# Graph convolution and mixture of experts: first-layer expert weights loaded slot by slot from DRAM, gate products all on VectorE

**Trace summary.** One profiled execution on the slowest core, in us unless ns is written; L12 is line 12 of the kernel. 1 busy time (PEld: TensorE's weight loads), 2 busy tenths in 40 slices (PEclk: granted clock), 3 DMA queues, 4 the chain that ended last, 5 costly groups with the idle time before them and its releaser, 6 DMA issues.

```text
span 576.2 us, 13083 instructions
## 1 busy us (share of the span) xinstructions
PE 465.9 (81%) x3793; PEld 448.6 (78%) x3793; DVE 432.9 (75%) x1819; ACT 327.0 (57%) x902; POOL 358.7 (62%) x354
## 2 busy tenths in 40 slices
PE   2768999999998898988868889999998889888000
PEld 2668989999898888888757878999998888788000
DVE  4575796989898897877585785445479899889775
ACT  3133446453645436664445556677788888888433
POOL 2374645464544468777776377767777777377770
PEclk9797999999999989798987999999999999999555
DMA  7798887888789783666826245666856777586641
GB/s 197 251 315 265 285 257 268 267 279 262 274 260 307 219 301 131 233 201 199 240 98 207 79 143 161 179 180 168 228 157 182 219 212 210 158 225 174 176 127 42
DMA packets 127572, 120.04 MB, mean 208 GB/s; under 512 B 8432, under 2 KB 111120, under 8 KB 127376
## 3 DMA queue, kind: packets, MB, share of 16 engines
q1 hardware_dynamic: 117568, 101.73, 56.8%
q0 software_dynamic: 8192, 16.79, 10.3%
q10 hardware_dynamic: 1744, 0.69, 0.7%
HBM read 69.37 MB, written 41.94 MB: 193 GB/s over the span
## 4 chain that ended last, share of the span: by engine, by line
PE 34%; DVE 28%; issue 12%; DMA 10%; ACT 9%; POOL 4%; SPq 1%; DVEq 1%; POOLq 0%; ACTq 0%
PE AG L712 11%; DMA adj_st<-in_adj 7%; PE AG L538 6%; PE AG L731 6%; POOL gath L480 4%; DVE vv L1112 4%; DVE st L1055 3%; PE TR L697 3%; PE GP L731 2%; ACT xn L797 2%; DVE sm L1103 2%; PE TR L731 2%; DVE mm_ L1128 2%; ACT hid L980 2%; DVE ysb L1407 2%
## 5 line engine op out<-in xcount | busy, mean ns | idle before, releaser
L470 POOL DMA_INDIRECT expert_inputs<-xhat,pos x128 | 125.8, 983 | 53.1 <-issue 38.6
L480 POOL DMA_INDIRECT gath<-expert_outputs,pos x128 | 126.0, 984 | 49.3 <-issue 47.3
L712 PE MATMUL AG<-w2b,hid 128*128 x768 | 122.5, 283 | 10.8 <-DVE ysb L1407 7.3
L712 PEld LDWEIGHTS AG<-w2b,hid 128*128 128x128 f32 x768 | 102.3, 194 | 15.6 <-issue 15.0
L538 PE MATMUL AG<-zp,mask_even 128*128 128x258 f32 (+1 forms) x512 | 80.7, 302 | 10.1 <-DVE vv L1112 6.1
L980 ACT ACTIVATE hid<-AG,wc 128x128 f32<-128x128 f32 x224 | 70.2, 369 | 30.8 <-PE AG L731 30.7
L1407 DVE TENSOR_TENSOR ysb<-AG,w2b 128x128 f32<-128x128 f32 x192 | 54.6, 284 | 42.1 <-PE AG L712 40.9
L538 PE MATMUL AG<-zp,mask_odd 128*128 128x258 f32 (+1 forms) x512 | 80.5, 302 | 5.9 <-DVE vv L1112 3.7
L731 PE MATMUL AG<-xsT,wc 128*128 128x128 f32 x448 | 71.4, 283 | 15.2 <-ACT hid L980 9.9
L835 ACT ACTIVATE ee<-vv,neg 128x256 f32<-128x256 f32 x64 | 32.6, 509 | 81.0 <-DVE vv L1112 80.1
L538 PEld LDWEIGHTS AG<-zp,mask_even 128*128 128x128 f32 x512 | 68.5, 199 | 12.3 <-issue 11.0
(11 more groups left out here) (153 smaller groups left out, 945.9 us busy)
## 6 DMA issues: line engine op xcount, KB each, us to landing
adj_st<-in_adj SPq DMA_DIRECT2D x32, 1024.0 KB, 7.2
expert_inputs<-zero SPq DMA_DIRECT2D x48, 256.0 KB, 8.0
xs<-expert_inputs SPq DMA_DIRECT2D x48, 256.0 KB
expert_outputs<-ysb SPq DMA_DIRECT2D x48, 256.0 KB
xhat<-in_x SPq DMA_DIRECT2D x8, 512.0 KB, 8.2
residual<-x1b SPq DMA_DIRECT2D x8, 512.0 KB, 4.5
xhat<-xn SPq DMA_DIRECT2D x8, 512.0 KB
out<-h SPq DMA_DIRECT2D x16, 256.0 KB, 4.0
```

Source lines behind the costliest of these rows:

```text
L470: pool.indirect_dma_start(xs_d[g][:, :], bass.IndirectOffsetOnAxis(ap=pos[:, b, k, t:t + 1], axis=0), xhat2[:, b * T + t, :], None).then_i ...
L480: pool.indirect_dma_start(gath[c % 4][:, t * KSEL + k, :], None, y_d[g][:, :], bass.IndirectOffsetOnAxis(ap=pos[:, n // T, k, n % T:n % T ...
L712: m = nc.tensor.matmul(YB[r % 2][:, 0:H], hid[:, r % 4, half, :], w2b2[:, bass.ds(e, 1), half * H:(half + 1) * H] .rearrange("p o c -> p ( ...
```

**Old kernel.**

| what | value |
|---|---|
| time, median of 3 | 580.97 us (577.82 to 582.04) |
| profiled execution | 577.94 us, span 576.2 us |
| PE / DVE / ACT / POOL busy | 465.9 / 432.9 / 327.0 / 358.7 us |
| DMA moved | 120.04 MB, mean 208 GB/s |
| copies to `wc` on DVE | 195, 59.4 us in all |
| gathers on POOL | 128, 126.0 us in all |

**Computes.**

```python
def ffn(x, gate_w, gate_b, w1, b1, w2, b2, gamma, beta):      # E=16, H=128, F=256, K=2
    topk_vals, topk_idx = top_k(x @ gate_w + gate_b, 2)
    topk_w = softmax(topk_vals)
    h = relu(einsum('bsh,ehf->bsef', x, w1) + b1)
    expert_out = einsum('bsef,efh->bseh', h, w2) + b2
    sel = take_along_axis(expert_out, topk_idx[:, :, :, None], axis=2)
    y = x + sum(topk_w[..., None] * sel, axis=2)
    return layernorm(y) * gamma + beta
x = x + gnn(layernorm(x), adj == 1)
x = x + ffn(layernorm(x), ...)
```

**Patch.**

`w1b1` and the copies go. `wc` gets 16 buffers, and SyncE loads each slot's w1 (128 KB) from DRAM, 12 slots ahead, by an address that it reads from the map of experts. ScalarE takes the relu's bias from `b1c` at the slot's expert. ScalarE's gate products go; VectorE does the second four as four instructions with gate and sum in one, in place of one sum over the quad. SyncE's order of transfers within an oct is rewritten slot by slot.

```diff
-        w1b1 = sb("w1b1", [P, E, WCOLS])
+        wc = sb("wc", [P, NWC, F])                      # NWC = 2 * OCT
...
+            def w1_load(s, e):
+                wait(sp, pe_up, s - NWC + 1)
+                sp.dma_start(wc[:, s % NWC, :], w1_d[bass.ds(e, 1), :, :].rearrange("e h f -> (e h) f"))\
+                    .then_inc(wc_in[s % NWC], 16)
...
-            sp.dma_start(w1b1[:, :, 0:F], w1_d.rearrange("e h f -> h e f")).then_inc(w1_in, 16)
+            sp.wait_ge(dve_tiles, 1)
+            of_next = list(experts_of(0, WLEAD))          # WLEAD = 12
+            for q in range(WLEAD):
+                w1_load(q, of_next[q])
...
+            def oct_io(o):
...
+                for r in range(OCT):
+                    s = o * OCT + r
+                    if s + WLEAD < O0[NG] * OCT:
+                        w1_load(s + WLEAD, of_next[o % 2 * OCT + r])
+                    if r == 2 and o > 0:
+                        y_store(2 * o - 1, max(k for k in range(NG) if O0[k] <= o - 1), 1)
+                    if r == 2:
+                        if 2 * o + 3 < 2 * O0[NG]:
+                            xs_load(2 * o + 3, max(k for k in range(NG) if O0[k] <= o + 1), 1)
+                    if r == 6:
+                        y_store(2 * o, g, 0)
+                        if o + 2 in O0[1:NG]:
+                            arrived(O0.index(o + 2))
+                        if o + 2 < O0[NG]:
+                            xs_load(2 * o + 4, max(k for k in range(NG) if O0[k] <= o + 2), 0)
+                    if r == 7 and o >= C0 + 2:
+                        out_store(o - C0 - 2, o % 2)
+                        x1_load(o - C0)
...
-                    pe.wait_ge(dve_wc, s + 1)
+                    pe.wait_ge(wc_in[s % NWC], 16 * (s // NWC + 1))
...
-                                                 ACT.Relu, bias=wc[:, r, B1C + half:B1C + half + 1])
+                                                 ACT.Relu, bias=b1c[:, bass.ds(e, 1), half:half + 1]
+                                                 .rearrange("p o c -> p (o c)"))
...
-                    if o >= C0 and r in GATED:
-                        gated(o - C0, GATED[r])
...
-                dve.wait_ge(act_gated, c + 1)
+                dve.wait_ge(gathered[c % 4], (c // 4 + 1) * 16 * QT * KSEL)
...
-                V.tensor_tensor(y, y, y2[:, :, 1, :], ALU.add).then_inc(dve_gath, 1)
+                for t in range(QT):
+                    n = c * QT + t
+                    m = V.scalar_tensor_tensor(y[:, t, :], y2[:, t, 1, :], gates[:, n, 1:2], y[:, t, :],
+                                               ALU.mult, ALU.add)
+                m.then_inc(dve_gath, 1)
...
-                    copy_weights(s + AHEAD, r + AHEAD, ex[EPAD + AHEAD + r])
```

More of the change, by code:

```diff
@@ L42, in gnn_moe_kernel @@
     CT = O0[NG] - C0
-    B1C, B2C = F, FH * H
-    WCOLS = F + FH
+    B2C = FH * H
+    NWC = 2 * OCT
     PW = N // PAIRS
@@ L149, in gnn_moe_kernel @@
         with ExitStack() as graph_phase:
-            graph_phase.enter_context(nc.sbuf_tensor("below_adj_st", [P, E * WCOLS - 2 * T * PW], f32))
             adj_st = graph_phase.enter_context(nc.sbuf_tensor("adj_st", [P, 2, T, PW], i32))
@@ L154, in gnn_moe_kernel @@
             mask[1] = graph_phase.enter_context(nc.sbuf_tensor("mask_odd", [P, T, T, P], f32r))
-        w1b1 = sb("w1b1", [P, E, WCOLS])
+        wc = sb("wc", [P, NWC, F])
         w2b2 = sb("w2b2", [P, E, FH * H + H])
-        wc = sb("wc", [P, OCT, WCOLS])
         hid = sb("hid", [P, 4, FH, P])
@@ L181, in gnn_moe_kernel @@
         conv_w_in, w_in = sem("conv_w_in"), sem("w_in")
-        w1_in, w2_in, b2_in = sem("w1_in"), sem("w2_in"), sem("b2_in")
+        wc_in = [sem(f"wc_in{n}") for n in range(NWC)]
+        w2_in, b2_in = sem("w2_in"), sem("b2_in")
         x_in = sem("x_in")
@@ L195, in gnn_moe_kernel @@
         pe_b1, pe_bias = sem("pe_b1"), sem("pe_bias")
-        act_b1, act_b1c = sem("act_b1"), sem("act_b1c")
+        act_b1 = sem("act_b1")
         pe_xT, pe_hT, pe_yT = sem("pe_xT"), sem("pe_hT"), sem("pe_yT")
@@ L217, in gnn_moe_kernel @@
         pe_xsT, act_xsT = sem("pe_xsT"), sem("act_xsT")
-        dve_wc, pe_up, act_h = sem("dve_wc"), sem("pe_up"), sem("act_h")
+        pe_up, act_h = sem("pe_up"), sem("act_h")
         pe_y, dve_y = sem("pe_y"), sem("dve_y")
@@ L224, in gnn_moe_kernel @@
         dve_rstdc, act_nc = sem("dve_rstdc"), sem("act_nc")
-        act_gated = sem("act_gated")
         def wait(eng, s, v):
@@ L262, in gnn_moe_kernel @@
         LAG = 2
-        AHEAD = 3
+        WLEAD = 12
         N_CONV, N_SMALL = 6, 5
@@ L306, in x1_load, with experts_of @@
                 sp.dma_start(uc[c % 2], x1_d[:, c * QT:(c + 1) * QT, :]).then_inc(x1_in[c % 2], 16)
+            def experts_of(s, n):
+                return nc.values_load_multi_w_load_instructions(
+                    emap[0:1, bass.ds(EPAD + s, n)], engines=(mybir.EngineType.SP,), min_val=0, max_val=E - 1,
+                    skip_runtime_bounds_check_because="place_tiles() clamps them to 0..E-1")[1]
+            def w1_load(s, e):
+                wait(sp, pe_up, s - NWC + 1)
+                sp.dma_start(wc[:, s % NWC, :], w1_d[bass.ds(e, 1), :, :].rearrange("e h f -> (e h) f"))\
+                    .then_inc(wc_in[s % NWC], 16)
             def clear(pieces):
@@ L375, in out_store @@
                 sp.dma_start(dst, oc[:, u, :, :]).then_inc(o_out[u], 16)
[L377 to L390, removed]
+            def oct_io(o):
+                g = max(g for g in range(NG) if O0[g] <= o)
+                if o % 2 == 0:
+                    of_next[:] = experts_of(o * OCT + WLEAD, min(2 * OCT, (O0[NG] - o) * OCT - WLEAD))
+                for r in range(OCT):
[16 more added lines that the diff above has]
+                        x1_load(o - C0)
+                    if s == 7:
+                        keep(NB - 1)
+                        keep_x1(NB - 1)
             def arrived(g):
@@ L401, in _ @@
             xs_load(2, 0, 0)
[L402 to L414, removed]
+            for o in range(O0[NG]):
+                if o == EARLY:
+                    sp.wait_ge(dve_tiles, NG)
+                if o == C0 - 2:
+                    x1_load(0)
+                    x1_load(1)
+                oct_io(o)
+            y_store(2 * O0[NG] - 1, NG - 1, 1)
             for c in range(CT - 2, CQ):
@@ L731, in oct @@
                         m = nc.tensor.matmul(bank[:, half * P:(half + 1) * P],
-                                             wc[:, r, half * P:(half + 1) * P],
+                                             wc[:, s % NWC, half * P:(half + 1) * P],
                                              xsT[:, u, t * P:(t + 1) * P], start=True, stop=True)
@@ L890, in step @@
                             y_evac(i - 2, u)
[L891 to L894, removed]
                     if conv2:
@@ L940, in routing @@
                     evac(yT, 1, 2, pe_yT, NB * 2, act_yT)
[L942 to L953, removed]
             def combine_rstd(c):
@@ L968, in combine_norm @@
                     m.then_inc(act_nc, 1)
-            GATED = {0: (0, 1), 1: (2, 3), 2: (4, 5), 4: (6, 7)}
             NORMED = {5: (0,), 6: (1,), 7: (2, 3)}
             def oct(o, last=False, early=False):
+                if o % 2 == 0:
+                    of_two[:] = nc.values_load_multi_w_load_instructions(
+                        emap[0:1, bass.ds(EPAD + o * OCT, 2 * OCT)], engines=(mybir.EngineType.Activation,),
+                        min_val=0, max_val=E - 1,
+                        skip_runtime_bounds_check_because="place_tiles() clamps them to 0..E-1")[1]
                 for r in range(OCT):
                     s = o * OCT + r
+                    e = of_two[o % 2 * OCT + r]
                     act.wait_ge(pe_up, s + 1)
@@ L994, in oct @@
                         combine_norm(o - C0 - 1, NORMED[r])
+            of_two = []
+            act.wait_ge(dve_tiles, 1)
+            act.wait_ge(act_b1, 1)
             for o in range(EARLY):
@@ L999, in _ @@
             nc.scalar.activation(gp[:], gq[:], ACT.Exp).then_inc(act_gp, 1)
+            act.wait_ge(dve_tiles, NG)
             for o in range(EARLY, O0[NG]):
@@ L1002, in _ @@
             for c in range(CT - 1, CQ):
-                if c >= CT:
-                    gated(c, range(QT * KSEL))
                 combine_rstd(c)
@@ L1252, in softmax, with experts_of @@
                 link(V.tensor_tensor(gates[:, :, 1], gates[:, :, 0], gp[:], ALU.mult))
[L1254 to L1260, removed]
+            def experts_of(s, n=2 * OCT):
                 return nc.values_load_multi_w_load_instructions(
@@ L1264, in experts_of @@
                     skip_runtime_bounds_check_because="place() clamps them to 0..E-1")[1]
[L1266 to L1273, removed]
             def step(i, parity):
@@ L1310, in step @@
                 for p in range(PAIRS):
-                    if p == PAIRS - 1 and not conv1:
-                        first_copies()
```

(4 more changed lines are left out.)

**After the run.** The edit cost 1.5% of the run time.

The changed kernel takes 586.92 us (median of 4 runs, 585.43 to 590.26) against 579.39 us in the same series: a ratio of 1.0146 (95% interval 1.0102 to 1.019). It is slower, by less than 2%.

What follows compares the result with a forecast made beforehand. Oct 20 and the gathers behind it set the end; transfers take over nearly VectorE's pace. Oct 20 8 x 0.2 us later, 1 us back in the tail, perhaps 1 to 2 us in routing octs: 580 us, range 567 to 594.

Steps and rivals of the forecast that it cites:

- an exchange: In combining octs, VectorE and ScalarE free up, but transfers take over nearly the pace VectorE held; almost no change, 580 us.
- What sets the end: oct 20 (the twentieth, the last of the third group) and the gathers behind it: At the end: it follows oct 20's store, by at most 8 to 10 us; the last 48 gathers take about 60 us.
- a freer VectorE in the first octs: In the routing octs, VectorE with less work was to give back perhaps 1 to 2 us.
- VectorE falls by 1.7 us per combining oct and ScalarE by 1.6, so both fit in about 8.4 us: In combining octs, copies and ScalarE's 4 x 402 ns go, so both engines need about 8.4 us in place of 9.7.
- An oct's transfers are priced by their bytes alone: Per combining oct, 2.0 MB plus eight weight loads of 131 KB, 1.05 MB, set against an achievable DMA rate.
- Plain octs, near 2.7 MB, just fit and keep 8.2 us: In the plain octs, transfers near 2.7 MB were to just fit within TensorE's pace of 8.2 us per oct.
- The transfers hold a combining oct at about 310 GB/s, 9.9 us: In combining octs, DMA at about 310 GB/s sets 9.9 us per oct, making oct 20 8 x 0.2 us later.
- The tail gives back 1 us: In the final quad after the last gathers, the change was to gain about 1 us.

**Why the prediction was wrong.**

The forecast was almost no change, 580 us, and the reason was an exchange: VectorE and ScalarE give up the octs' pace, and the transfers take it over at about the same level. Measured were 586.92 us, slower by 1.46%. **The main cause is the reading of expert numbers into registers, which the change puts on ScalarE and on SyncE.** With the reads taken from both engines, and every byte, every load and the new order of transfers left in place, the kernel took 569.28 us, 0.9864 of the time before. With them taken from one engine alone it took 586.51 us (ScalarE) or 586.05 us (SyncE).

- *What sets the end: oct 20 (the twentieth, the last of the third group) and the gathers behind it.* Right. The last 48 gathers take the same time in both kernels, the tail behind them is 14.1 and 14.2 us, and the 9.3 us by which oct 20 is stored later (500.62 to 509.89 us) are the 9.2 us of the span. Oct 8 was out 0.9 us earlier (388.79 to 387.92 us), near the 1 to 2 us expected of a freer VectorE in the first octs, but as a remainder of larger terms. By VectorE's last bias add of the fourth oct the changed kernel was 7.9 us ahead (343.56 against 351.42 us; the granted TensorE clock from 300 to 310 us was 0.88 against 0.65, so how much of it is VectorE's is open). The next four octs gave back 4.5 us (38.0 in place of 33.5), and the late store most of the rest (from that oct's last bias add to the first gather 6.4 us in place of 3.9).

- *VectorE falls by 1.7 us per combining oct and ScalarE by 1.6, so both fit in about 8.4 us.* The busy times fell, by less: VectorE from 8.4 to 7.2 us per oct (57.28 us for 488 TensorE records before, 45.03 for 448 after), ScalarE from 8.4 to 7.4. Both had the room. The conclusion failed, and this is the step that missed: busy time leaves out the reads of registers, which were put at nothing although the change takes a weight's address and a bias by the slot's expert. ScalarE reads 16 expert numbers at the head of every second oct and stands still for 2.8 to 4.2 us before a relu that TensorE waits for. SyncE reads its own 16 in 3.3 us, ahead of a store that VectorE waits for. A combining oct took 10.4 us with the reads and 9.6 without them.

- *An oct's transfers are priced by their bytes alone.* The sum had no line for SyncE's own time, and this was missed with the reads. A load costs it some 0.5 us to issue (three in 1.5 us from 440.18 us on), so eight loads and six other transfers make about 7 us per combining oct, and the reads add 3.3 / 2 = 1.65: about 8.6 us, in order. A store behind them leaves late: the one at 441.76 us left only after 5.8 us of loads and reads. With the reads made one by one on both engines, 0.28 us each, eight loads take 8 x 0.84 = 6.7 us in place of about 4, and the kernel took 600.89 us, VectorE waiting 51.7 us for stores.

- *Plain octs, near 2.7 MB, just fit and keep 8.2 us.* They did not keep it: the four after oct 8 took 37.4 us in place of 33.3, about 4 of the 10.1 us that were lost between oct 8 and oct 20. It was not the bytes, since without the reads and with all of them plain octs made 174 records in 20 us, 8.3 us each. (The forecast was also at odds with itself here: at the 310 GB/s that it took for combining octs, 2.7 MB need 8.7 us.)

- *The transfers hold a combining oct at about 310 GB/s, 9.9 us.* The traffic came (298 GB/s at a share of 0.96 in a window of 20 us), but the bytes alone did not hold the octs. With loads of 16 KB, DMA at 209 GB/s and a share of 0.75, TensorE made 458 records in 65 us against 448 with the full loads, and the kernel took 582.3 us, still 1.0% over before. Without the reads the DMA moved 316 GB/s at a share of 1.03 while TensorE made 488 records, as many as in the kernel before: 9.6 us per oct. With the reads the eight combining octs up to oct 20 took 4.7 us more than before, where the forecast had 8 x 0.2 = 1.6. That the changed kernel's oct of 10.4 us lies near the forecast's 9.9 is luck: the reads made it.

- *The tail gives back 1 us.* It did not. ScalarE's four products of the last quad, 1.28 us, are gone, but VectorE's four take 1.15 in place of the sum's 0.69, and the last quad starts when VectorE has finished the quad before it (573.89 us, behind a chain of 8.6 us per quad), not when its gather has landed.

Why did one set of reads alone win nothing? The two blocks fall in the same stretch: SyncE was held in its loads and reads from 358.99 to 365.47 us, ScalarE stood until 364.18. Taking away ScalarE's gap lets the octs run on into the late store: VectorE's waits for stores rose from 18.4 to 33.3 us. Taking away SyncE's reads brings those waits to 2.1 us, and ScalarE's gaps of 3 to 4 us remain. Each was enough to hold the octs. Loads of 16 KB brought the waits for stores down as well, to 1.1 us, and again ScalarE's gaps remained; so how the late stores divide between SyncE's time and the bytes that are under way is not shown. Fewer bytes with no reads on ScalarE alone would tell, and was not tried.

Left open: what holds the combining octs once the reads are gone. They pass at 72 / 488 x 65 = 9.6 us, just as before the change and not at the 8.4 us that VectorE and ScalarE would allow by the forecast, with DMA at a share of 1.03. That fits the forecast's exchange, in which the transfers take over the pace, but it is not shown: fewer bytes together with no reads was not tried. The share of the shift of the products is open too: with ScalarE's products put back the kernel took 589.6 us, 1.0213 of before (1.0151 to 1.0276), against 1.0146 with them on VectorE.

**What to carry to other kernels.**

When operands or addresses come to depend on data, charge every engine that reads the index, queue engines included: here about 0.2 us per number, in a block that no busy time shows, at the place in program order where it stands. Count the issuing engine's own time per period (issues, reads, waits in order) beside the bytes, above all where small loads share a queue with stores that somebody waits for. When one suspect is removed and nothing moves, remove two together before you drop either: two stalls in the same stretch hide each other.

**What had not been expected of the hardware.**

Reading one number at a time is dearer than 16 at once: 0.28 us against 3.29 / 16 = 0.21 us on SyncE (0.24 in a later block, of 3.83 us).

A transfer from a fixed address costs SyncE as much to issue as one from a register's address: four loads of w1 in a row, where nothing else held them, took 1.9 to 2.4 us from registers' addresses and 1.9 to 2.2 from fixed ones.

A gap was followed by a lower TensorE clock. In the run in which SyncE read nothing, TensorE stood still for 4.17 us up to 363.83 us, and then ran at a granted clock of 0.50, of its two levels the lower (1.2 GHz), for some 6 us. Windows of that run (stretch and length; busy us and records of TensorE, its weight loads, VectorE, ScalarE, GpSimd; granted clock, DMA share, GB/s):

```profile
362.00:364.00 2.00, 0.17 (x1) 0.18 (x2) 0.00 (x0) 0.94 (x4) 1.64 (x2) 0.81 1.02 276
364.00:366.00 2.00, 2.00 (x10) 2.00 (x11) 0.29 (x1) 1.21 (x4) 1.39 (x3) 0.50 0.74 250
366.00:368.00 2.00, 2.00 (x11) 2.00 (x11) 0.29 (x1) 0.89 (x3) 1.70 (x2) 0.50 0.19 66
368.00:370.00 2.00, 2.00 (x12) 2.00 (x11) 0.29 (x1) 0.92 (x4) 1.39 (x3) 0.50 0.16 57
370.00:372.00 2.00, 2.00 (x19) 2.00 (x18) 0.57 (x2) 1.24 (x4) 1.54 (x2) 0.99 0.34 94
```

33 records in 6 us in place of some 57, at the 19 in 2 us of the last row: 2 to 3 us lost on top of the gap. In the changed kernel's own profile the clock stood at 1.00 throughout 310 to 540 us.
